# A hybrid attention kernel: the first batch's neighbourhood scores taken directly instead of through memory

### What does this kernel compute?

```
x = x + conv_attention(x)                 # L0: 256 x 256 scores per batch, softmax, values
g = group_norm(x, 32 groups)              # statistics over all positions of one batch
q, k, v = g@wq+bq, g@wk+bk, g@wv+bv       # L1: 8 heads of 8 channels
s[i, j] = q[i].k[j]/sqrt(8) + rpb[i - j]  # only j in the 7 x 7 window of i
x = x + softmax(s) @ v
```

### What does the change do?

Eight things are changed together.

1. Batch 0 no longer goes through the stacks. `project0` multiplies XN1 with weights laid out so that head h's 8 channels stand in the 32-partition group h % 4, and the scores of a head are fp32 matmuls over those 32 partitions (`max_direct`, `exact_direct`). A maximum tile of head n + 2 and an exact tile of head n are issued in turn, which lie in different partition groups and write different banks. ACT makes K1 in two halves (`keys1`, a mask keeps one of two heads in a group), DVE makes Q1.
2. Batches 1 to 3 keep the stacks. Their low part is made by POOL (`low_part`) instead of DVE, and their projections, parts and norms are placed between the heads of batch 0.
3. Norm statistics come in three groups (batch 0, batch 1, batches 2 and 3) instead of two, and each is applied a step later.
4. The diagonal is gone: `exact_biases` uses the maximum itself, repeated over 128 columns, as the stationary operand and slices of the identity as the moving one: four bf16 matmuls of 128, 48, 48 and 128 columns in place of two of 176. POOL has no work per head left.
5. PE adds the bias in heads 3 and 7 of batches 1 to 3 alone, as two fp32r matmuls of 352 columns; before it was heads 1, 4 and 7 of all batches with six bf16 matmuls of 176. In batch 0 DVE adds all eight.
6. POOL makes the parts of that bias after the parts of the queries and keys; before it was in between the norms.
7. The weights of L1 come with the weight table WAs, which SP now loads ahead of the key bias.
8. The four groups of `keep_warm` that stood between L0 and the loop (2, 4, 6 and 8 matmuls) are gone.

```diff
-PE_HEADS = (1, 4, 7)
+PE_HEADS = (3, 7)
+        def on_pe(n):
+            return n >= NH and n % NH in PE_HEADS
+        X1T_BANK = (0, 5, 6, 7)
+        NORM_GROUPS = ((0, 1), (1, 1), (2, 2))
 # SP
+            sp.dma_start(WAs[:, :], wa).then_inc(sem("wa_landed"), 16)
             sp.dma_start(biasK[:, :, :], bias_k).then_inc(sem("biasK_landed"), 16)
-            sp.dma_start(WAs[:, :], wa).then_inc(sem("wa_landed"), 16)
-            store_parts(sp, 0, 2, 3)
-            store_parts(sp, 0, 3, 0)
-            load_stack(sp, 0, [("keys", 1), ("queries", 0), ("queries", 1)])
 # POOL
+            group_scale(0)
+            group_scale(1)
+            low_part(1)
+            group_scale(2)
+            for b in range(2, B):
+                low_part(b)
+            (the bias parts of two heads: cast, subtract, cast, and the identity as fp32r)
-                    pool.tensor_tensor(
-                        diag1[:, b % 2, h, :].rearrange("p (q k) -> p q k", q=TB),
...
 # PE
-            project(0)
+            project0()
             turn_p0(3)
             turn_x1(1)
-            turn_x1(2)
-            attend0(3)
-            keep_warm(WARM["update"], bank[7])
-            turn_x1(3)
-            keep_warm(WARM["group"], bank[7])
-            pair(1, 1, 3)
-            keep_warm(WARM["scale"], bank[7])
-            project(1)
-            project(2)
-            project(3)
+            pe.wait_ge(sem("x1"), 3)
+            values1(0, TB, bank[2])
+            def max_direct(h, q):
+                r = head_rows(h)
+                return pe.matmul(bank[h % 2][:, q * SPAN:q * SPAN + SPAN], Q1[r, q * P:q * P + P],
+                                 K1[r, h // QUAD, OFF[q]:OFF[q] + SPAN], start=False, stop=(q == TB - 1), ...)
+            def exact_biases(n):
+                pe.wait_ge(sem("nm1"), n + 1)
...
+                for k in range(TB):
+                    for q in range(TB):
+                        lo, hi = max(OFF[k], q * P), min(OFF[k] + SPAN, q * P + P)
+                        pe.matmul(bank[2 + n % 2][:, k * SPAN + lo - OFF[k]:k * SPAN + hi - OFF[k]],
+                                  nm1[:, b, h, q:q + 1].to_broadcast([P, P]), identb[:, lo - q * P:hi - q * P], ...)
+                if on_pe(n):
+                    for i in range(2):
+                        pe.matmul(bank[2 + n % 2][:, 0:TB * SPAN], identr[:, :],
+                                  bias_part[:, i, PE_HEADS.index(h), :], ...)
+            def direct_scores(n):
+                if n + 2 < NH:
+                    max_bias(n + 2)
+                exact_biases(n)
+                for i in range(TB):
+                    if n + 2 < NH:
+                        mx = max_direct(n + 2, i)
+                    ex = exact_direct(n, i)
+            first_two()
+            attend0(3)
+            turn_x1(2)
+            pair(1)
             for n in range(B * NH + LAG):
+                if n < NH:
+                    direct_scores(n)
+                elif n < B * NH:
+                    if n + AHEAD < B * NH:
+                        max_stacked(n + AHEAD)
+                    exact_stacked(n)
+                if n == 0: turn_x1(3)
+                if n == 1: project(1)
+                if n == 2: pair(2)
+                if n == 4: project(2)
+                if n == 5: project(3)
+                if n == 7:
+                    values1(TB, T, bank[7])
+                    for ahead in range(NH, NH + AHEAD):
+                        max_stacked(ahead)
 # DVE, inside its loop over n
+                if n == 0: group_stats(3); group_moments(2)
+                if n == 1: lower_parts(1)
+                if n == 2: group_variance(2)
+                if n == 5: lower_parts(2)
+                if n == 6: lower_parts(3)
 # ACT, inside its loop over n: high_part(1) at 1, normed0(2) and (3) at 3,
 # high_part(2) at 5, high_part(3) at 6, values1(TB, T) at 8
```

### What does the profiler show before the change?

One profiled execution on the slowest core, in us unless ns is written; L12 is line 12 of the kernel. 1 busy time (PEld: TensorE's weight loads), 2 busy tenths in 40 slices (PEclk: granted clock), 3 DMA queues, 4 the chain that ended last, 5 costly groups with the idle time before them and its releaser, 6 DMA issues. The chain is left out here.

```text
span 174.4 us, 3192 instructions
## 1 busy us (share of the span) xinstructions
PE 152.9 (88%) x1114; PEld 106.7 (61%) x1114; DVE 114.5 (66%) x382; ACT 71.9 (41%) x190; POOL 54.2 (31%) x82
## 2 busy tenths in 40 slices
PE   7999879999999997998579999898999876899930
PEld 2698638498888875884235544366794624588720
DVE  2037746688778987637564459648759299886873
ACT  2455404144535354432546243557442600456050
POOL 7052369586556562404300005500002221000030
PEclk9999998799999999999999999999999999999985
DMA  5992052557400000373000000000000000000002
GB/s 162 368 391 49 22 151 55 155 135 194 135 8 6 2 0 4 74 244 124 0 0 0 0 0 0 4 2 0 2 0 0 4 0 0 0 0 0 4 0 62
DMA packets 6954, 10.27 MB, mean 59 GB/s; under 512 B 2703, under 2 KB 5464, under 8 KB 6554
## 3 DMA queue, kind: packets, MB, share of 16 engines
q1 hardware_dynamic: 6736, 9.68, 18.3%
q10 hardware_dynamic: 202, 0.38, 0.9%
HBM read 8.49 MB, written 1.57 MB: 58 GB/s over the span
## 5 line engine op out<-in xcount | busy, mean ns | idle before, releaser
L450 PE MATMUL bank<-onesb 128*128 128x512 bf16 x149 | 38.6, 404 | 1.0 <-DVE onesb L1189 1.0
L450 PEld LDWEIGHTS bank<-onesb 128*128 128x128 bf16 x149 | 14.8, 105 | 16.8 <-issue 3.5
L406 POOL TENSOR_TENSOR half_mem<-identb,nm 128x256 bf16<-128x256 bf16 x32 | 19.5, 614 | 12.4 <-DVE nm L1266 12.2
L1266 DVE TENSOR_REDUCE nm<-bank 128x2 bf16<-128x352 f32 x32 | 16.3, 516 | 5.5 <-PE bank L604 5.2
L1015 ACT ACTIVATE mid_mem<-mid_mem 128x352 f32<-128x352 f32 x20 | 9.9, 497 | 19.1 <-DVE mid_mem L1277 19.1
L622 PE MATMUL bank<-stack_mem 72*128 72x176 bf16 x64 | 13.7, 240 | 0.0
L628 PE MATMUL bank<-half_mem,onesb 128*128 128x176 bf16 x64 | 13.5, 239 | 0.0
L602 PE MATMUL bank<-stack_mem 72*128 72x176 bf16 x64 | 12.7, 241 | 0.3 <-DVE nm L1266 0.3
L604 PE MATMUL bank<-half_mem,identb 128*128 128x176 bf16 x64 | 12.6, 239 | 0.0
L1277 DVE TENSOR_TENSOR mid_mem<-bank,bias_mem 128x352 f32<-128x352 f32 x20 | 10.2, 513 | 0.0
L626 PE MATMUL bank<-bias_mem,identb 128*128 128x176 bf16 x72 | 9.3, 238 | 0.0
(11 more groups left out here) (279 smaller groups left out, 348.5 us busy)
## 6 DMA issues: line engine op xcount, KB each, us to landing
stack_mem<-qk_parts SPq DMA_DIRECT2D x21, 96.0 KB
bias_mem<-bias_q SPq DMA_DIRECT2D x1, 1408.0 KB, 8.1
bias_mem<-bias_k SPq DMA_DIRECT2D x1, 1408.0 KB, 11.1
mid_mem<-w SPq DMA_DIRECT2D x1, 1024.0 KB, 7.2
qk_parts<-half_mem SPq DMA_DIRECT2D x4, 192.0 KB, 2.6
qk_parts<-half_mem SPq DMA_DIRECT2D x4, 128.0 KB, 2.4
mid_mem<-w2b SPq DMA_DIRECT2D x1, 512.0 KB, 8.0
WAs<-wa SPq DMA_DIRECT2D x1, 380.1 KB
```

Of the source, the lines that this page charges most:

```text
L406: pool.tensor_tensor(diag1[:, b % 2, h, :].rearrange("p (q k) -> p q k", q=TB), identb[:, :].unsqueeze(1).to_broadcast([P, TB, P]), nm1[:, ...
L450: pe.matmul(idle[:, :].rearrange("p (k q) -> p k q", k=4), onesb[:, :], onesb[:, :].unsqueeze(1).to_broadcast([P, 4, P]), start=True, stop ...
L1266: dve.tensor_reduce(nm1[:, n // NH, n % NH, :], bank[n % 2][:, 0:TB * SPAN].rearrange("p (q k) -> p q k", q=TB), AX.X, ALU.max, negate=Tru ...
```

### What were the times without the change?

| what | us |
|---|---|
| median of 3 runs | 178.56 |
| lowest and highest run | 177.26, 178.88 |
| the profiled execution, device time | 176.17 |
| its span, first to last instruction | 174.4 |
| the stretch from the first score matmul to the last exact score | 33.06 to 67.5 |

### What was expected?

PE was taken to set the loop's pace (busy 33.82 of 34.57 us). 37.45 + 0.8 + 26.4 = 64.65 against 67.55 won 2.8 us: 173.4 profiled, 175.8 by median; range 173.5 to 180.2.

### What happened to the run time?

New time over old: 0.967, so faster.

The changed kernel took 174.91 us in the median of four runs, against 178.72 for the kernel before beside it; the ratio is 0.967 with an interval of 0.956 to 0.978. The ratios here leave out runs more than 1.5% above the fastest of their kernel, the medians don't. Two later series gave 0.983 (0.975 to 0.991) and 0.978 (0.970 to 0.985). So the change wins, by 1.7 to 3.3% in the three series, where 2.8 us (1.6%) were forecast, and how much it wins depends on the granted clock of the runs.

A forecast was written before the change was run, and what follows sets the result against it.

The forecast's parts named there:

- two allowances for waiting: Batch 0: 1.2 us for the norm and 0.8 for hand-overs; batches 1 to 3: PE's share 0.94 instead of 0.978.
- The estimate of 1.01: Batch 0: a group of four direct tiles takes 0.77 + 0.24 us if two row groups gain 1.53 times.
- The wait for the norm: Batch 0: PE waits once for a norm, 1.2 us, as the way back was estimated at 3.4 us.
- The 0.8 us for hand-overs: Batch 0: operations placed between heads delay the next maximum, one or two such delays, 0.8 us added.
- The 6.2 us of finishing: Batches 1 to 3: DVE's finishing of three batches, old loop's 28.59 less 52 x 0.43, part of DVE's 24.3.
- Rival (3): Batches 1 to 3: PE holds its pace beside DVE, kernel at 173.9 us; chance 0.17.
- the 64.65: End of the loop: forecast time of the last exact score, 37.45 + 0.8 + 26.4, against 67.55 before.
- Rival (4): Batch 0: the granted clock falls while PE waits and runs short matmuls, up to 1.7 us, 177.5; chance 0.09.
- (1): Batch 0: the directs don't overlap, seven groups cost 4.1 us more, kernel at 179.9; chance 0.18.
- (2): Batch 0: the directs overlap in part, 1.01 us a group, 1.3 us lost, kernel at 177.1; chance 0.09.
- (5): Subtraction of the maximum: repeated weights load slowly, 32 x 0.3 = 9.6 us, kernel some 185; chance 0.07.
- (6): Start of batch 1: its stacks land four or more us late, loop starts no earlier, about 178.5; chance 0.04.

The follow-up runs named there:

- the bare one: The changed kernel with both maximum tiles of a head issued before both exact tiles; its profiled execution had no clock fall in the loop: 171.83 us, ratio 0.982.

### Why the prediction fell short

The median of 174.91 us lies inside the stated range. What failed is the size of the gain, and in the working two allowances for waiting, one in each part of the sum.

**Start and batch 0.** The first bias matmul came at 19.76 (20.1 forecast), the first direct at 20.16 (20.5). Directs ran two at a time at 0.80 us a group (0.83). The estimate of 1.01 from the Trainium skill's figure (TensorE: Matmul & The Clock Gate, Part 3, "Measured speedup vs the span model") did not come true: two row groups lost nothing here. The subtraction 0.17 (0.165) and the fp32r pair 0.41 (0.42) were right. Batch 0's PE work was 16.68 (16.15). The wait for the norm was 0.44 instead of 1.2. The 0.8 us for hand-overs were not needed: apart from the norm PE never waited. So 1.56 of the 2.0 us allowed for waiting were not used, and 0.53 of more work took a third of that back. First stacked bias 36.88, forecast 38.25.

**Batches 1 to 3: the step that failed.** PE's work was forecast as 24.8 and measured as 24.60. But the prediction set DVE's work at 24.3, "as much as PE", and so lowered PE's share to 0.94, which made 26.4 of it. DVE's work was 22.67. The 6.2 us of finishing that were taken over from the old loop held 0.86 us of slow instructions beside POOL's diagonals (four scalings at 415 ns instead of 306, three additions at 426 instead of 285). Some 0.7 more is a matter of counting, by estimate: a maximum that follows a wait adds 0.52 us to the busy time and not the 0.43 of the tally, and the old loop has eleven such rows, the bare one five; one statistics instruction more, 0.2 us, fell into the old stretch. On top of the 6.2 came 1.2 of waiting for POOL. "POOL's diagonal goes away; that wins no PE time" is the sentence that is wrong. It holds for the old kernel, where leaving out the diagonal alone won nothing (1.001). In the new one it gave DVE its slack, and the slack let PE keep a share of 0.983. The run with the diagonals back shows it. Rival (3), PE holds its pace, is what happened: the 64.65 are the end of the last exact score's step, which without a fall stood at 61.88, 1.39 us earlier for batch 0 and 1.38 for the loop.

**The allowance was not without a ground.** With all biases on DVE its share fell to 0.946. The sum went wrong in which of the two engines has more to do, and by how much.

**The clock.** Rival (4) came true as well, together with (3), though behind batch 0 and not in it: 3.4 us at half clock from 38.3, some 1.5 us lost, and a second fall ahead of the routing. "Granted clock 1.00 from 20 on" was wrong. Bare, 67.47 - 61.80 = 5.67 us are won at the last exact score; the profiled execution kept 3.28. The last step, from the profiled execution to the median, took the gain as equal in each; with the falls the medians differ by 3.4 to 3.8.

**The other rivals.** (1) and (2) fell with the pairs of starts, (5) with 0.17 us for the subtraction, (6) with the first stacked bias at 36.88, which waited for nothing: SP's last load of batch 1 was issued by 30.24 + 2.66 = 32.9 (33.4 forecast). POOL's bias parts were done at 39.3, ahead of head 11.

**What stays open.** What brings the fall near 38 on in some runs, and lets it last 3.4, 6.8, 10.2 or 13.7 us, is not settled. Nor is how the gain divides among the eight parts.

### What carries over to other kernels?

Before you allow for two equally loaded engines, take the durations of the second one apart: which of its instructions are slow, or wait, only because of the engine that the change relieves. An instruction on a third engine that no PE wait names can still set PE's pace, by way of the engine that PE hands its work to. And compare two kernels at the same mean granted clock beside the medians, and look where the falls lie: here, of 5.67 us won bare, 3.28 were left at the end of the profiled execution, and the two falls cost about what is missing (1.49 at the last exact score, 1.10 over the unread matmuls of the routing).

### What did the runs show of the hardware?

- Two fp32 tiles of 32 rows in different partition groups run side by side (starts 0.01 us apart, four tiles in 0.80 us), even when another tile of the first group stands between them in the program.
- A bf16 stationary operand that repeats one column 128 times loads at the usual pace: four matmuls of 128, 48, 48 and 128 columns step 0.17 us.
- PE at 16.68 of 17.12 us busy still lost the clock 1.4 us behind that stretch (to 0.50, at 38.30); with the same 3.09 us of work just ahead (34.90 to 38.30) it kept it in another run. Each microsecond at 0.50 cost this loop 0.43 to 0.45, nearly the half that a loop bound by PE alone would lose.
- A GpSimd multiplication of 0.61 us that lies across a VectorE addition with two SBUF inputs makes it 486 ns instead of 285 (two such additions in the run with the diagonals back).
